# Turning the next but one expert's rows earlier, ahead of the gated product, in a mixture of experts

**Trace summary.** How to read it: one execution, slowest core, us unless ns; L and a number is a source line. 1 busy time by engine, 2 the same in 40 slices (tenths; PEclk the granted TensorE clock), 3 DMA queues, 4 the chain that set the end, 5 groups by cost and what they waited for, 6 DMA issues and landing times. The chain is left out here.

```text
span 3077.6 us, 34983 instructions
## 1 busy us (share of the span) xinstructions
PE 2647.0 (86%) x10754; PEld 1876.6 (61%) x10754; DVE 1699.5 (55%) x3194; ACT 1025.7 (33%) x1882; POOL 1329.6 (43%) x1499
## 2 busy tenths in 40 slices
PE   8822999999949999999999989999998059999997
PEld 7821555555537777777777777777776035555554
DVE  6876222222147777797777787777885841222221
ACT  4520111111134454454454544544553011111111
POOL 1131454445424554444554444544543034444553
PEclk9656999999979999999999999999998579999999
DMA  6642999999820111110111100111100349999996
GB/s 216 209 174 100 336 336 333 330 328 336 254 62 1 42 44 43 41 43 2 43 43 43 41 29 15 43 43 41 43 30 32 125 144 325 326 332 314 341 337 187
DMA packets 125505, 469.67 MB, mean 153 GB/s; under 512 B 14704, under 2 KB 14960, under 8 KB 124656
## 3 DMA queue, kind: packets, MB, share of 16 engines
q1 hardware_dynamic: 82416, 359.45, 32.2%
q0 software_dynamic: 43008, 109.34, 13.6%
HBM read 380.53 MB, written 88.21 MB: 152 GB/s over the span
## 5 line engine op out<-in xcount | busy, mean ns | idle before, releaser
L1345 PE MATMUL c_chunk<-c_xt_hi,w_in_hi 128*128 128x512 f32 x1024 | 417.2, 407 | 1.4 <-DVE c_xt_lo L1048 1.4
L1346 PE MATMUL c_chunk<-c_xt_lo,w_in_hi 128*128 128x512 f32 x1024 | 410.6, 401 | 0.0
L1347 PE MATMUL c_chunk<-c_xt_hi,w_in_lo 128*128 128x512 f32 x1024 | 409.8, 400 | 0.0
L1066 DVE SCALAR_TENSOR_TENSOR c_temp<-c_xs,c_taps,c_temp 128x512 f32<-128x512 f32 x384 | 372.6, 972 | 30.4 <-ACT c_temp L1232 8.2
L1295 POOL TENSOR_TENSOR c_half_lo<-c_gated,c_half_hi 128x512 fp32r<-128x512 f32 x128 | 199.4, 1557 | 267.8 <-ACT c_half_hi L1202 267.8
L1329 POOL TENSOR_TENSOR c_half_lo<-c_gated,c_half_hi 128x512 fp32r<-128x512 f32 x128 | 165.9, 1296 | 207.7 <-ACT c_half_hi L1210 207.7
L1385 PE MATMUL c_out<-c_w_out_hi,c_half_hi 128*128 128x512 f32 x512 | 217.8, 425 | 12.9 <-ACT c_half_hi L1210 12.9
L1347 PEld LDWEIGHTS c_chunk<-c_xt_hi,w_in_lo 128*128 128x128 f32 x1024 | 196.1, 191 | 47.8
L1345 PEld LDWEIGHTS c_chunk<-c_xt_hi,w_in_hi 128*128 128x128 f32 x1024 | 196.3, 192 | 46.2 <-DVE c_xt_lo L1048 1.8
L1346 PEld LDWEIGHTS c_chunk<-c_xt_lo,w_in_hi 128*128 128x128 f32 x1024 | 196.1, 192 | 44.2
L1386 PE MATMUL c_out<-c_w_out_lo,c_half_hi 128*128 128x512 f32 x512 | 214.0, 418 | 0.0
(11 more groups left out here) (211 smaller groups left out, 5177.9 us busy)
## 6 DMA issues: line engine op xcount, KB each, us to landing
ma_w<-moe_w SPq DMA_DIRECT2D x192, 768.0 KB, 7.1
mb_w<-moe_w SPq DMA_DIRECT2D x192, 768.0 KB, 7.4
r_x<-x SPq DMA_DIRECT2D x16, 1024.0 KB, 6.3
x<-r_x SPq DMA_DIRECT2D x16, 1024.0 KB, 6.9
c_x<-x SPq DMA_DIRECT2D x16, 1024.0 KB, 5.5
x<-c_x POOLq DMA_DIRECT2D x16, 1024.0 KB, 4.9
out<-c_x POOLq DMA_DIRECT2D x16, 1024.0 KB, 4.8
w_stage<-w_in SPq DMA_DIRECT2D x4, 1024.0 KB, 4.8
```

The source lines that it names most:

```text
L1066: conv = dve.scalar_tensor_tensor(out=t, in0=xs[m % 2][:, tap:tap + GW], scalar=taps[:, m, tap:tap + 1], in1=t, op0=ALU.mult, op1=ALU.add)
L1345: pe.matmul(bank, a[0], b[0], start=start, stop=False)
L1346: pe.matmul(bank, a[0], b[1], start=False, stop=False)
L1347: return pe.matmul(bank, a[1], b[0], start=False, stop=stop)
```

**Old kernel.**

- median of 3 runs: 3088.03 us (3087.55 to 3094.76)
- span of the profiled execution: 3077.6 us
- TensorE busy, whole span: 2647.0 us, 86%
- HBM traffic, whole span: 152 GB/s
- 300 to 700 us (first mixture): TensorE busy 391.27 of 400 us, DMA share 0.96 to 1.01
- 2530 to 2700 us (second mixture): TensorE busy 162.83 of 170 us, clock 1.00, DMA share 0.99, 326 GB/s
- 2850 to 3000 us (second mixture): TensorE busy 149.41 of 150 us, clock 1.00, DMA share 1.02, 339 GB/s

**Reference program.**

```python
def _moe_forward(hidden_states, gate_w, w_gate, w_up, w_down):
    ...                                  # 64 experts, the best 8 for each row
    dispatch = dispatch.at[flat_e, pos].set(x_rep, mode='drop')   # at most 128 rows an expert
    g = jax.nn.silu(jnp.einsum('ech,eih->eci', dispatch, w_gate)) # 512 -> 384
    u = jnp.einsum('ech,eih->eci', dispatch, w_up)
    y = jnp.einsum('eci,ehi->ech', g * u, w_down)                 # 384 -> 512
    ...
    out = (y_tok * w[:, None]).reshape(T, TOP_K, H).sum(axis=1)
...
x = x + 0.5 * _L0_ffn_ref(_layernorm(x, axis=-1), ...)
x = x + _L0_attn_ref(_layernorm(x, axis=-1), ...)
x = x + 0.5 * _L0_ffn_ref(_layernorm(x, axis=-1), ...)
```

**Change tried.** TensorE turns the rows of expert e+2 right behind the gate product of e+1, ahead of the turn of the gated product of e, and not behind the up product. ScalarE's copy of the turned rows moves ahead of its copy of the turned gated product, to keep the order in which they are made. No instruction is added or removed.

```diff
@@ scalar, body(i, k, e)
                 if not beyond(e + 1):
                     silu(e + 1, k + 1)
+                if not beyond(e + 2):
+                    copy_xt(e + 2, k)
                 act.wait_ge(gu_turned, e + 1)
                 act.activation(guT[k % 2][:, :, :].rearrange("p k c -> p (k c)"), gu_ps[:, :], ACT.Copy)\
                    .then_inc(guT_made, 1)
-                if not beyond(e + 2):
-                    copy_xt(e + 2, k)
@@ tensor, body(i, k, e)
                 if not beyond(e + 1):
                     gate(i + (k + 1) // RING, e + 1, k + 1)
+                if not beyond(e + 2):
+                    turn_x(e + 2, k)
                 pe.wait_ge(gu_made, e + 1)
                 for c in range(KI):
                     mm = pe.transpose(gu_ps[:, c * P:(c + 1) * P], gu[k % 2][:, c * P:(c + 1) * P],
...
                 mm.then_inc(gu_turned, 1)
                 if not beyond(e + 1):
                     up(i + (k + 1) // RING, e + 1, k + 1)
-                if not beyond(e + 2):
-                    turn_x(e + 2, k)
                 pe.wait_ge(guT_made, e + 1)
```

**After the run.** Run time stayed within half a per cent, up by 0.44%.

The changed kernel takes 3097.81 us (median of 5 runs, 3095.93 to 3103.27), against 3087.55 us (5 runs, 3078.75 to 3094.76) for the kernel before beside it: a ratio of 1.0044, 95% interval 1.0025 to 1.0063, which is some 14 us slower (the two medians themselves lie 10.3 us apart). The direction and the range of the forecast hold. The size does not: 34 us were forecast.

A forecast was written before the change was run, and what follows sets the result against it. The prediction took a two-expert loop through the accumulating stores, 8.9 us an expert, to overtake TensorE's 8.5. A loss of 0.27 us over 2 x 62 experts gave 3088 + 34 = 3122 us, between 3092 and 3165.

The forecast's parts named there:

- The lead to spare: Expert stages: normalised rows appear 2.06 us before their turn, normalisation takes 0.55 of it; 1.5 us spare against 2.91 wanted.
- The rows come behind the store: Expert stages: a later expert's rows are fetched behind an accumulating store, so normalised rows appear only just after it ends.
- TensorE waits, and the results come late for the store: Expert stages: rows wanted 2.91 us earlier make TensorE wait; later down products then make results late for the store.
- The loop of store, rows, turn, down product, result and store, 17.8 us for two experts: Dependency loop spanning two experts: 14.85 us and hidden before, 17.8 after, or 8.9 an expert over TensorE's 8.5.
- The loss of 0.27 us an expert: Expert stages: estimated net loss, between 0 and 0.5 us an expert; 2 x 62 experts make 34 us.
- the 22 waits for 26.9 us: Kernel before: rows already late for TensorE 22 times, 26.9 us in all, counting only the weight loads.
- The stores give part of it back by getting shorter: Accumulating stores, 8.0 and 8.4 us each: claimed to shorten under less traffic, returning part of the loss; no separate size.
- The way to the other side, that an earlier turn takes the present waits away: Rival: TensorE falls back once, stores shorten, early turns remove present waits; about 3075 us, chance of faster 0.08.

**Why the direction was right and the size wrong.**

The main cause of the 14 us is that TensorE asks for the normalised rows 2.91 us earlier than before, while they still appear only after an accumulating store that stands ahead of their fetch. The lead to spare was 1.5 us. With the fetch moved one expert earlier, the old order took 3039.8 us and the new one 3038.4: rows in time, the order costs nothing. With the fetch left alone they took 3088 and 3098. Measured in the two mixtures alone, late rows cost the old order 35.8 us already and the new one 51.7. ScalarE's order of copies isn't the cause: with TensorE's new order and ScalarE's old one the kernel took 3105.7 us.

**The rows come behind the store: right in time; why they do is open.** Over both stages each of the 120 fetches of a table row that had a store ahead of it landed after that store: 0.65 to 5.64 us after it in the kernel before (median 0.89), 0.62 to 1.68 us in the changed one (median 0.79). With the stores left out the waits nearly vanished and the times fell to 3038.6 (old order) and 3043.3 us (new). The fetches' own time from issue to landing fell little by that, from 5.0 to 4.4 us for the table row and from 5.6 to 5.5 for the rows of x in the second mixture; GpSimd no longer waited for the landing of a store (57 times of 64 before, in that mixture) and issued them sooner. So the wait ahead of the store has its share in the lateness, and the place in the queue was not tested by itself. On the queue the Trainium skill, page "DMA: Bandwidth & Descriptors", section "SWDGE vs HWDGE vs iDMA", says that only one is allocated for the DMAs that GpSimd issues, and its section "Two DMAs through the same engine are not ordered" that within one queue of one engine descriptors start in order. The traces agree that one queue carries them and that no fetch landed ahead of its store; they don't show the order of descriptors.

**TensorE waits, and the results come late for the store: right.** Waits of a weight load for the normalised rows rose from 23 to 60 in the second mixture, and stores that waited for their result from 7 to 17.

**The loop of store, rows, turn, down product, result and store, 17.8 us for two experts: right in its length.** The trace after has 17.74 us from a store to the store two experts later, and median steps of 8.91 and 8.84 us. That this loop alone sets the pace is not shown: the row of stores by itself, 7.9 us each in the median and some 0.9 between two, comes to 8.8 us an expert, and 47 of the 64 stores of the second mixture waited for the one ahead. In the pair measured here the result was ready at 2832.67 us, half a microsecond before GpSimd went on at 2833.21 us, behind the landing of the store ahead. So the close match of 17.74 and 17.8 is in part luck.

**The loss of 0.27 us an expert: wrong, and this is the step that failed.** It held the new loop's 8.9 us against TensorE's undisturbed 8.5 us and took a part off for shorter stores. The old order didn't run at 8.5. That was its median; its mean was 8.70 and 8.78 us in the two stages, since a few steps were very long. The forecast had the sign of it in hand, the 22 waits for 26.9 us, and read them as a small matter. The mean rose by 0.20 and 0.05 us, 15.9 us over 126 steps, or 0.13 an expert. The forecast's own loop, 17.8 / 2 = 8.9, held against the old mean of 8.74, gives about 0.15 an expert and some 19 us, near what was measured (an estimate, made afterwards). The longest of the old steps, 13.4 us from result to result, in VectorE's timeline of the kernel before:

```profile
2832.20 0.75 DVE L770 TENSOR_SCALAR mb_result<-mb_down,mb_tab 128x512 f32<-128x512 f32 x1 [2.59 <-PE mb_down L849]
2840.12 0.55 DVE L750 TENSOR_SCALAR mb_xn<-mb_xg,mb_tab 128x512 f32<-128x512 f32 x1 [7.17 <-DMA mb_tab<-tab,mb_fetched]
...
2845.58 0.75 DVE L770 TENSOR_SCALAR mb_result<-mb_down,mb_tab 128x512 f32<-128x512 f32 x1 [4.45 <-PE mb_down L849]
```

VectorE waits 7.17 us for the fetch, TensorE behind it, and then the old order goes on at 8.51 us until the next such case. The new order has hardly any lead to lose: it pays 0.3 to 0.4 us in the typical step, and its longest steps are 10 us. It exchanged a few long waits for a steady short one, and the difference of the two is the result.

**The stores give part of it back by getting shorter: not seen.** From issue to landing the stores took 7.7 us in the median before and 7.9 after (both stages). Before, then after:

```profile
DMA to landing us min/median/max: 4.7/7.7/9.4
```

```profile
DMA to landing us min/median/max: 4.8/7.9/9.2
```

**The way to the other side, that an earlier turn takes the present waits away: wrong.** It made them more. Only the fetch moved earlier, or the stores left out, took them away.

What stays open: why some fetches of the old order land much later than others behind their store, by which path the stores delay the fetches, and where the 8 us in the mixer, between the two stages, come from that the kernels with the earlier fetch save besides.

**What to carry to other kernels.**

Hold the pace that a change brings in against the mean step of the kernel before, taken over the whole stage, and not against a clean step out of its timeline: here 8.87 against 8.74 gives the sign and the size, 8.87 against 8.51 nearly three times too much. Before a consumer is moved earlier in an engine's order, compare the move with the lead of its input (2.91 us against 1.5 here); if it is larger, the producer has to move first. One expert more of prefetch gained 48 us here (some 36 of them in the mixtures), and with it the order made no difference. A chain of waits that runs through the stores for 78% of its length doesn't prove that their length sets the pace: with the rows fetched earlier the stores remained, their number and bytes unchanged and 61 of 64 still waiting for the one ahead, yet they landed in 7.6 us in place of 7.7, and the chain became TensorE's.

**What was not expected of the hardware.**

A nearly full DMA share didn't mean that DMA was the limit. In 2530 to 3000 us the kernel before, and then the new order with the earlier fetch (columns: us, busy us of TensorE's matmuls, its weight loads, VectorE, ScalarE, GpSimd, then granted clock, DMA share and GB/s):

```profile
2530.00:3000.00 470.00, 455.39 (x1539) 257.20 (x1538) 97.58 (x160) 77.87 (x159) 228.71 (x371) 1.00 0.99 329
```

```profile
2530.00:3000.00 470.00, 470.00 (x1604) 270.86 (x1603) 101.81 (x220) 78.44 (x167) 238.32 (x388) 1.00 1.01 342
```

The share stood at 0.99 while 13 GB/s more were to be had, and TensorE was gapless with them. Its pace was then its own: 8.45 us an expert, against 8.46 in the old order without the stores, at a share of 0.83. The Trainium skill, page "Perfetto Trace Analysis", section "Identifying the Most-Contended Engine", says that occupancy misleads for DMA and that the utilization of the memory is to be used in its place; these two rows agree on the first half: the share hardly moved where the rate did.

The idle time of TensorE understates its short waits: a matmul of 512 columns is listed at about 0.59 us while the next starts 0.43 us behind it, so a gap of a tenth or two vanishes in the listed ends. Distances between equal instructions of successive experts (15.9 us more over both stages) showed what idle time (3 us more in the waits of its matmuls for the rows, 41.7 to 44.4) did not.
